# The first two units of a cross-attention are prepared inside the self-attention ahead of it

### Which function is being tuned?

```python
def _L0_attn_ref(x, Wq, bq, Wk, bk, Wv, bv, gamma, beta):      # 8 heads of 32, B, S, D = 4, 512, 256
    xn = (x - mu) * jax.lax.rsqrt(var + LN_EPS) * gamma + beta
    q, k = (xn @ Wq + bq), (xn @ Wk + bk)                      # split into heads
    v = (xn @ Wv + bv).reshape(B, S, H, D)
    p = jax.nn.softmax(scores, axis=-1)
    att = jnp.einsum('bhst,bhtd->bhsd', p, v)
    return att.reshape(S, B, D, H).sum(axis=-1).reshape(B, S, D)

def _L0_xattn_ref(x, c, Wq, Wk, Wv, Wo):                       # 16 heads of 64, context of 1024 rows
    q, k, v = x @ Wq, c @ Wk, c @ Wv                           # split into heads
    mask = jnp.all(c == 0, axis=-1)
    scores = jnp.where(mask, -jnp.inf, jnp.einsum('bhsd,bhdn->bhsn', q, k) * D ** -0.5)
    return jnp.einsum('bhsn,bhnd->bhsd', jax.nn.softmax(scores, axis=-1), v) @ Wo

x = _layernorm(x + _L0_attn_ref(x, ...))
x = _layernorm(x + _L0_xattn_ref(x, ctx_1024, ...))
...
```

### What does the change do?

Both stages now share some tiles and one set of semaphores; the cross-attention's preparing steps are moved to a class that both stages call. The self-attention calls them in its units 5 to 7 and its last two windows, brings the outputs of its unit 5 (the second half of batch 2) forward, and its last sum is made differently. The cross-attention starts at u = -1, without what is already made; the self-attention's last output (`aot` and what belongs to it) stands four windows later, measured from the first scores.

```diff
+            close = {(6, 3): [("mul", 5, 0)], (7, 1): [("ot", 5, 0), ("add", 5, 0), ("ot", 5, 1), ("add", 5, 1)],
+                     (7, 2): [("ot", 5, 2), ("add", 5, 2), ("ot", 5, 3), ("add", 5, 3)], (7, 3): [("st", 5, 0)], (8, 0): [("nr", 5, 0)],
+                     (8, 1): [("tp", 5, 0), ("tp", 5, 1)]}
+            early = {(5, 0): [("x.cs", 0, 0)], (5, 1): [("x.cs", 0, 1)], (5, 2): [("x.ws", 0, 1), ("x.ws", 0, 0), ("x.ind", 0, 0)],
+                     (5, 3): [("x.k", 0, 0)], (6, 0): [("x.k", 0, 1), ("x.qs", 0, 0)], (6, 1): [("x.mb", 0, 0), ("x.q", 0, 0)],
+                     (6, 2): [("x.mb", 0, 1), ("x.kb", 0, 0), ("x.v", 0, 0), ("x.max", 0, 0), ("x.max", 0, 1)],
+                     (6, 3): [("x.max", 0, 2), ("x.max", 0, 3), ("x.v", 0, 1), ("x.max", 0, 4), ("x.max", 0, 5)],
+                     (7, 0): [("x.ws", 1, 1), ("x.ws", 1, 0), ("x.max", 0, 6), ("x.max", 0, 7), ("x.k", 1, 0), ("x.max", 0, 8)],
+                     (7, 1): [("x.max", 0, 9), ("x.k", 1, 1), ("x.max", 0, 10), ("x.max", 0, 11)],
+                     (7, 2): [("x.max", 0, 12), ("x.q", 1, 0), ("x.max", 0, 13)],
+                     (7, 3): [("x.max", 0, 14), ("x.v", 1, 0), ("x.max", 0, 15), ("x.mq", 0, 0)],
+                     (8, 0): [("x.v", 1, 1), ("x.max", 1, 0), ("x.max", 1, 1), ("x.turn", 0, 0)],
+                     (8, 1): [("x.max", 1, 2), ("x.max", 1, 3)]}
...
-                return o
+                return o + close.get((u, t), []) + early.get((u, t), [])
...
                             pe.wait_ge(s["one"], 2)
-                            pe.wait_ge(s["add"], 6 * (v + 1))
+                            pe.wait_ge(s["add"], 6 * v + (6 if v < n - 1 else 2))
+                            pe.wait_ge(s["exp"], 8 * (v + 1))
+                            rest = [] if v < n - 1 else [8 * v + 4, 8 * v + 6]
                             for h in range(4):
-                                m = pe.e.matmul(bank[head(h), :], onef[:], A[h // 2][:, h % 2, :], start=True, stop=True)
+                                tiles = [A[h // 2]] + [Pt[(r + h // 2) % 6] for r in rest]
+                                for i, src in enumerate(tiles):
+                                    m = pe.e.matmul(bank[head(h), :], onef[:, 0:32], src[:, h % 2, :], start=i == 0, stop=i == len(tiles) - 1)
...
-                    if 0 < gt < n * T and gt % T > 0:
+                    if 0 < gt < n * T - 2 and gt % T > 0:
                         for pp in range(2):
...
-            before = {(-2, 3): [("arec", 7, 0)], (-1, 2): [("amul", 7, 0)], (0, 0): [("aot", 7, 0)], (0, 1): [("aot", 7, 1)],
-                      (0, 2): [("aot", 7, 2)], (0, 3): [("aot", 7, 3)], (1, 0): [("ast", 3, 0)], (1, 1): [("anr", 3, 0)],
-                      (1, 2): [("atp", 3, 0)], (1, 3): [("atp", 3, 1)]}
+            before = {(0, 1): [("arec", 7, 0)], (0, 3): [("amul", 7, 0)], (1, 0): [("aot", 7, 0)], (1, 1): [("aot", 7, 1)],
+                      (1, 2): [("aot", 7, 2)], (1, 3): [("aot", 7, 3)], (2, 0): [("ast", 3, 0)], (2, 1): [("anr", 3, 0)],
+                      (2, 2): [("atp", 3, 0)], (2, 3): [("atp", 3, 1)]}
+            done = [("ws", 1), ("cs", 0), ("qs", 0), ("ind", 0), ("mb", 0), ("kb", 0), ("k", 1), ("q", 1), ("v", 1), ("mq", 0), ("turn", 0)]
 
             def windows():
-                return [(u, t) for u in range(-3, n + 3) for t in range(T)]
+                return [(u, t) for u in range(-1, n + 3) for t in range(T)]
...
+                    if any(name == other and v <= last for other, last in done) or name == "max" and 16 * v + i < 20:
+                        continue
...
             def begin(e, clears=False):
+                e.wait_ge(begun["dev"], 8)
+                e.wait_ge(begun["ev"], 8)
+                e.wait_ge(begun["mul"], 7)
                 enter(e, 1, clears)
                 e.wait_ge(ln["xt"], 4 * 7)
```

More of the change, by code:

```diff
@@ L198, in dve_spread, with l0_attention @@
                 dve.e.tensor_tensor(xv, vw[:, :, gi, :], xv, ALU.add).then_inc(done, 1)
-        def l0_attention(c, w_x, cT_x, ax):
+        def l0_attention(c, w_x, cT_x, ax, X, xs, step):
             n, T, NBK, scale = 8, 4, 3, 32 ** -0.5
@@ L208, in l0_attention @@
                                       "den0 den1 dc0 dc1 dr0 dr1 rb0 rb1")
+            wv = sbuf(c, "a_wv", [P, 2, 8 * D])
+            bvb = sbuf(c, "a_bvb", [P, 8 * D])
+            xh = sbuf(c, "a_xh", [P, NT // 2, D])
+            K, Q = ([[sbuf(c, f"a_{r}2{j}", [P, S], F32R) for j in range(2)]] for r in "KQ")
+            wk = sbuf(c, "a_wk", [P, 2, D])
             wq = sbuf(c, "a_wq", [P, 2, D])
-            wk = sbuf(c, "a_wk", [P, 2, D])
+            F = [sbuf(c, f"a_F{i}", [P, S]) for i in range(3)]
             wvs = sbuf(c, "a_wvs", [P, 2, D])
@@ L213, in l0_attention @@
             cols = sbuf(c, "a_cols", [P, 4, 2])
[L214 to L219, removed]
+            K = [[sbuf(c, f"a_K{i}{j}", [P, S], F32R) for j in range(2)] for i in range(2)] + K
+            Q = [[sbuf(c, f"a_Q{i}{j}", [P, S], F32R) for j in range(2)] for i in range(2)] + Q
             V = [sbuf(c, f"a_V{i}", [P, 4, P]) for i in range(3)]
@@ L258, in side @@
                     v = u + du
-                    second = name in ("ot", "add", "st", "nr", "tp") and v % 2 == 0
+                    second = name in ("ot", "add", "st", "nr", "tp") and (v % 2 == 0 or v == 5) or name == "mul" and v == 5
                     later = v == n - 1 and name in ("rec", "mul", "ot", "add", "st", "nr", "tp")
@@ L281, in take @@
                     name, v, i = prev
-                    if name == "turn":
+                    if name[:2] == "x.":
+                        step.freed(pe, name[2:], v, i)
+                    elif name == "turn":
                         pe.wait_ge(s["nm"], v + 1)
@@ L337, in pe_prog @@
                         b, hg = v // 2, v % 2
-                        if name == "pv":
+                        if name[:2] == "x.":
+                            step.pe(pe, name[2:], v, j, take(pe, name, v, j) if (name, v, j) in ring.at else None)
+                        elif name == "pv":
                             values(pe, v * T + j - 1)
@@ L403, in act_prog @@
                         b, hg = v // 2, v % 2
-                        if name in ("k", "q"):
+                        if name[:2] == "x.":
+                            step.act(act, name[2:], v, j, ring.bank(name, v, j) if (name, v, j) in ring.at else None)
+                        elif name in ("k", "q"):
                             p = 2 * v + (0 if name == "k" else 1)
@@ L440, in dve_prog @@
                         b, hg = v // 2, v % 2
-                        if name == "max":
+                        if name[:2] == "x.":
+                            step.dve(dve, name[2:], v, j, ring.bank(name, v, j) if (name, v, j) in ring.at else None)
+                        elif name == "max":
                             qt, pp = j // 2, j % 2
@@ L537, in sp_prog @@
                             sp.e.dma_start(cT_x[:], a["ctxT"][0]).then_inc(xw["c0"], 16)
-            return pe_prog, act_prog, dve_prog, pool_prog, sp_prog
-        def l0_cross(c, cT0, w0, ax, rt):
+                            sp.e.dma_start(X["w1"][:], a["x_w"][1]).then_inc(xw["w1"], 16)
+                        elif name == "x.v" and j == 1:
+                            sp.wait_ge(xs["vm"], 2 * (v + 1))
+                            sp.wait_ge(xs["proj"], 3 * (v + 1))
+                            sp.e.dma_start((w_x, X["w1"])[v][:], a["x_w"][v + 2]).then_inc(xw[f"w{v}"], 16)
@@ new lines, in l0_attention, with over, freed, pe @@
+            return (pe_prog, act_prog, dve_prog, pool_prog, sp_prog), s
+        class XSteps:
+            def over(self, X, s, cT, w, K, Q, V, kb, mb, Mq, NM, NBK):
+                self.X, self.s, self.cT, self.w, self.K, self.Q, self.V = X, s, cT, w, K, Q, V
+                self.kb, self.mb, self.Mq, self.NM, self.NBK = kb, mb, Mq, NM, NBK
+            def freed(self, pe, name, v, i):
+                s = self.s
+                if name == "max":
+                    pe.wait_ge(s["red"], 16 * v + i + 1)
+                elif name == "turn":
+                    pe.wait_ge(s["nm"], v + 1)
+                elif name in ("k", "q"):
+                    pe.wait_ge(s["lo"], 3 * v + (i + 1 if name == "k" else 3))
+                elif name == "v":
+                    pe.wait_ge(s["vc"], 2 * v + i + 1)
+                elif name == "mb":
+                    pe.wait_ge(xw["mb"], 2 * (v // 8) + i + 1)
+                elif name == "kb":
+                    pe.wait_ge(xw["kb"], v // 8 + 1)
+            def pe(self, pe, name, v, j, bank):
+                s, X, b = self.s, self.X, v // 8
+                if name == "max":
+                    qt, half, h = j // 4, j // 2 % 2, j % 2
+                    pe.wait_ge(s["hi"], 3 * (v + 1))
+                    pe.e.matmul(bank, self.Q[v % self.NBK][0][slice(64 * h, 64 * h + 64), qt * P:(qt + 1) * P],
```

(164 more changed lines are left out.)

128 lines of the change are left out of this document (20 added, 108 removed).

### Where does the old version spend its time?

The page is one execution under the profiler, slowest core; times in us unless marked ns, Lnnn a source line. Parts: engine busy times, 40 slices in busy tenths (PEclk is TensorE's granted clock), DMA queues, the critical chain, the costliest instruction groups (busy, mean ns, idle before and its releaser), DMA issues.

```text
span 2681.3 us, 42001 instructions
## 1 busy us (share of the span) xinstructions
PE 2489.1 (93%) x15874; PEld 1641.2 (61%) x15878; DVE 1503.1 (56%) x3440; ACT 1310.4 (49%) x2050; POOL 1276.0 (48%) x890
## 2 busy tenths in 40 slices
PE   6986999999999999999699999777999999989997
PEld 3433565565566555655599999745433343468886
DVE  3553555555555555554644454456678777555556
ACT  3554444444444444444255555323487777743332
POOL 5775566666766666566133333352332322134443
PEclk9997999999999999999699999889699899989998
DMA  2001000000000000000689999410010000000000
GB/s 109 10 14 56 13 19 28 13 20 13 28 13 21 19 13 13 20 7 1 242 327 337 337 333 339 157 48 2 26 29 20 20 18 13 15 23 24 24 18 32
DMA packets 61370, 188.71 MB, mean 70 GB/s; under 512 B 22616, under 2 KB 36592, under 8 KB 50288
## 3 DMA queue, kind: packets, MB, share of 16 engines
q1 hardware_dynamic: 55280, 168.70, 17.8%
q0 software_dynamic: 3584, 9.84, 1.3%
q10 hardware_dynamic: 2304, 7.49, 0.7%
HBM read 173.80 MB, written 9.70 MB: 68 GB/s over the span
## 4 chain that ended last, share of the span: by engine, by line
PE 80%; DVE 7%; POOL 5%; issue 4%; ACT 4%; DMA 0%; POOLq 0%; ACTq 0%; DVEq 0%; SPq 0%
PE PS L1505 10%; PE PS L689 8%; PE PS L672 7%; PE PS L2117 6%; PE PS L720 6%; PE PS L1119 4%; PE PS L1134 4%; PE PS L730 4%; PE PS L1517 4%; PE PS L2105 3%; PE PS L704 3%; PE PS L1152 3%; PE PS L753 2%; PE PS L676 2%; PE PS L1164 2%
## 5 line engine op out<-in xcount | busy, mean ns | idle before, releaser
L953 POOL TENSOR_TENSOR x_A<-x_A,x_P 128x1024 f32<-128x1024 f32 x190 | 450.9, 2373 | 206.1 <-ACT x_P L800 192.1
L880 DVE CUSTOM_DVE_ANT_0 x_junk<-PS,x_mb 128x512 bf16<-128x512 f32 x512 | 331.0, 685 | 352.0 <-PE PS L704 351.8
L800 ACT ACTIVATE x_P<-PS,x_kb 128x1024 f32<-128x1024 f32 x256 | 272.1, 1112 | 224.6 <-PE PS L676 224.4
L1256 DVE TENSOR_REDUCE y_Mx<-PS 128x1 f32<-128x512 f32 x512 | 324.2, 684 | 100.8 <-PE PS L1152 98.9
L1206 ACT ACTIVATE y_P<-PS 128x1024 f32<-128x1024 f32 x256 | 257.3, 1025 | 97.0 <-PE PS L1134 94.5
L1505 PE MATMUL PS<-m_xt,m_w 128*128 128x128 f32 x2496 | 288.0, 277 | 0.6 <-issue 0.6
L1505 PEld LDWEIGHTS PS<-m_xt,m_w 128*128 128x128 f32 x2496 | 284.8, 193 | 0.9 <-issue 0.9
L689 PE MATMUL PS<-x_P,x_V 128*64 128x512 f32 x1024 | 247.1, 604 | 0.0
L672 PE MATMUL PS<-x_Q,x_K 64*128 64x512 f32 x1536 | 230.2, 403 | 0.0
L1731 POOL TENSOR_TENSOR m_hp<-m_h,m_hp 128x512 fp32r<-128x512 f32 x78 | 99.0, 1270 | 266.1 <-ACT m_hp L1595 266.1
L2117 PE MATMUL PS<-n_xp,n_wp 128*128 128x512 f32 x816 | 201.8, 397 | 4.3 <-POOL n_wp L2240 4.3
(11 more groups left out here) (332 smaller groups left out, 4492.1 us busy)
## 6 DMA issues: line engine op xcount, KB each, us to landing
m_w<-in_m_w SPq DMA_DIRECT2D x39, 2048.0 KB, 8.1
m_v<-in_m_w SPq DMA_DIRECT2D x39, 1024.0 KB, 10.0
x_w<-in_x_w SPq DMA_DIRECT2D x32, 384.0 KB, 3.0
ys<-m_yb SPq DMA_DIRECT2D x39, 128.0 KB, 9.6
n_wg<-in_n_w SPq DMA_DIRECT2D x17, 256.0 KB, 2.6
x_cT<-in_ctxT SPq DMA_DIRECT2D x4, 1024.0 KB, 5.2
y_c<-in_ctxT SPq DMA_DIRECT2D x6, 512.0 KB, 3.6
n_wd<-in_n_w SPq DMA_DIRECT2D x17, 128.0 KB, 2.3
```

Of the source, the lines that this page charges most:

```text
L800: act.e.activation(Pt[gt % 6][:], PS[:, 2 * i:2 * i + 2, :], ACT.Exp, bias=kb[u // 8 % 2][:, kt:kt + 1], scale=scale).then_inc(s["exp"], 1)
L880: dve.e.tensor_tensor_reduce(junk[j % 2][:], ring.bank("max", v, j), mb[b % 2][:, half * 512:half * 512 + 512], 1.0, -3e38, ALU.add, ALU.m ...
L953: pool.e.tensor_tensor(A[u % 2][:], Pt[(gt - 1) % 6][:] if kt == 1 else A[u % 2][:], Pt[gt % 6][:], ALU.add).then_inc(s["add"], 1)
L1256: dve.e.tensor_reduce(Mx[v % 2][:, h, qt, half:half + 1], ring.bank("max", v, j), AX.X, ALU.max).then_inc(s["red"], 1)
```

### How long did it take before?

| | us |
|---|---|
| median of three runs (2678.96 to 2684.1) | 2683.62 |
| the profiled execution | 2683.07 |
| its span | 2681.3 |
| TensorE busy (93% of the span) | 2489.1 |
| VectorE busy | 1503.1 |
| ScalarE busy | 1310.4 |
| GpSimd busy | 1276.0 |
| GpSimd's sums of the cross-attention's probabilities, 190 of 2373 ns | 450.9 |
| VectorE's maxima of the cross-attention, 512 of 685 ns | 331.0 |

### What did the forecast say?

TensorE's waits and low clock from 224 us to the first cross scores bound it; 80 us of work at 87% busy gives 92 us, first scores 26 us earlier, less 2: 24 us, so 2660 us, range 2648 to 2675.

### What happened to the run time?

The kernel now needs 0.63% less time.

The changed kernel takes 2664.06 us (median of four runs, 2660.71 to 2666.99); the kernel before took 2681.29 us beside it. The ratio is 0.9937, with an interval of 0.9924 to 0.995: faster by 13 to 20 us.

What follows compares the result with a forecast made beforehand.

Steps and rivals of the forecast that it cites:

- the prediction's main step: Between self-attention unit 5 and the first cross scores: all the preparation moves into units 5 to 7, where TensorE idles.
- every microsecond at the first scores lasts to the end, less 2 us: Behind 280 us TensorE is busy 116.2 of 120 us, so first scores 26 us earlier give 24 us.
- The 2 us: Taken off the 26 us for the drain at the border and longer waits in the first cross unit.
- TensorE would be busy for 87% of the stretch: Unit 5 to first cross scores: 87% busy, against 83% in units 5 to 7, makes the stretch 92 us.
- TensorE would have 80 us of work: TensorE's work in the stretch: 51.2 us, plus about 27 at full clock, plus about 2 for the last sum.
- The moved work was to shrink from 38 to 27 us at full clock: TensorE's 38.0 busy us between 224 us and the first cross scores, at clock 0.70, come to about 27.
- about 2 us for two more tiles: TensorE's added work in the self-attention's last sum, about 2 us.
- taking GpSimd's last sums off the chain is part of the gain: Before the first cross scores: GpSimd's last sums, 2.34 us each, leave the chain where TensorE waited 6.15 us for them.
- the clock would come back: Behind 224 us: the granted clock of 0.70 becomes full clock, so 38.0 us of TensorE work come to about 27.
- the added steps might make TensorE wait in order for VectorE: Between two attention windows: each added step makes TensorE wait, nine windows grow by 7 us each; slower by over 0.2%, 0.06.
- The case in which the kernel would have become slower: Nine windows grow by 7 us each, first scores at about 287 us, 2691 us in all; chance 0.06.

### Why was the prediction right, and where it was off?

The prediction was 2660 us, 24 us less than before; measured were 2664.06 us, 17 us less, inside the range of 2648 to 2675. "Stretch" is here the time from the first scores of the self-attention's unit 5 to the first scores of the cross-attention.

**What made the kernel faster: the preparation moved into the self-attention's windows.** With the preparation alone put back into the cross-attention, the rest of the change kept, the stretch took 113.3 us, against 97.3 us in the changed kernel and 116.8 us before, and the kernel was no faster than before (ratio 1.0006, 0.9982 to 1.0031). So 15.9 of the 19.4 us come from there. This was the prediction's main step, work moved to where TensorE idles: TensorE idled for 28.2 us of the old stretch and for 12.4 us of the new one.

**That every microsecond at the first scores lasts to the end, less 2 us: right up to the expert stage, but not for the reason given.** The first scores came 21.2 us earlier (279.34 to 258.12; 1.8 of these were there at unit 5 already, ahead of the first added step), the first expert matmul 19.5 us earlier. The 2 us were meant for the border between the stages and for the first cross unit. The wait at the border, 1.20 us, stands ahead of the first scores; of the 1.7 us lost behind them 0.6 are gone by the first output projection of the cross-attention (369.4 us before, 348.8 us after), and where the rest went is open. Behind the first expert matmul the two profiled runs differ by 3.4 us in unchanged code, as other runs do, and so the spans differ by 16.1 us.

**That TensorE would be busy for 87% of the stretch: right, with some luck.** It was for 84.95 of 97.34 us, which is 87.3%. The share had been set a little above the 83% of units 5 to 7 before, without a working of the waits, and the 12.4 us of idle time hold one wait of 3.83 us that was not priced; with the step that caused it made earlier the share was 90%.

**That TensorE would have 80 us of work: too low, and this is the step that failed.** It had 84.95 us, and at 87% the 5 us more of work are the 6 us by which the stretch was longer than forecast (97.3 against 254 - 162.58 = 91.4 us). Two terms were mis-sized. The moved work was to shrink from 38 to 27 us at full clock, by 11 us. With GpSimd's last sums put back, so that TensorE had the matmuls of the kernel before, it was busy for 80.68 us against 88.58 us: 7.9 us less. Full clock was not kept everywhere in the new place: at 222.94 us, behind a wait of 2.09 us, six matmuls of a projection took 2.90 us at a granted clock of 0.50, where the same six took 1.66 us at 1.00 from 231.33 us. The last sum was to cost "about 2 us for two more tiles"; it took 5.36 us where it took 1.07 us with GpSimd's adds back, 4.3 us more. The three tiles of one head go to the same 32 columns of the array, one behind the other; put in an order where four heads in four column groups follow each other, the same matmuls took 2.71 us. The Trainium skill, "TensorE: Matmul & The Clock Gate", Part 3 on packing small matmuls, says that matmuls whose outputs lie in distinct column groups can run at the same time; the two orders, 5.36 and 2.71 us, agree with it.

**That taking GpSimd's last sums off the chain is part of the gain: wrong.** With the sums back on GpSimd, and all else as changed, the stretch took 93.2 us, 4.1 us less than in the changed kernel, and TensorE waited 0.12 us for them. Before, GpSimd added without a break from 216.91 to 230.84 us behind unit 7's windows, which began 3.8 us apart. With the preparation in them they begin 7.2 us apart, GpSimd idles between its adds, and they end in time. The two halves of the change are not worth the sum of what each is worth alone.

**That the clock would come back: right in kind, smaller in effect.** The granted clock behind 224 us rose from 0.70 to 0.97. But with the old order and the clock raised from 0.62 and 0.73 to 1.00 and 0.90 by matmuls that compute nothing, the stretch fell by 2.8 us only, since TensorE then waited longer for VectorE and ScalarE, and the clock still fell to 0.65 for the last 5.6 us of matmuls for the values.

**That the added steps might make TensorE wait in order for VectorE: it happened once.** VectorE's comparison of the context with zero held unit 6's maxima up, and TensorE waited 3.83 us. With this step alone made one window earlier the wait was 0.53 us and the stretch 94.4 us. The case in which the kernel would have become slower, nine windows longer by 7 us each, did not come. Units 5 to 7 have twelve windows, not nine, and their starts moved apart by 2.0 us each (5.2 to 7.2 us).

Not settled is how much of the whole time each of the smaller terms is worth: they were read from the stretch, as the code behind it varies by more than they are. No run takes back the earlier output of batch 2 alone, so its share of the remaining 3.5 us is not shown.

### What carries over to other kernels?

Fill an engine's idle time with work of the next stage, and then look again at work that was moved to that engine to save it a wait: GpSimd's sums, late in the old kernel, were in time once the windows had grown, and making them on TensorE had become a cost of 4 us. Where several small matmuls accumulate into different column groups, let the groups follow each other and the tiles be the outer loop (2.71 us against 5.36). A step put beside other work should be priced by a row that shows it beside such work (the comparison took 3.40 us, not 1.22), and stand where the engine has time, not ahead of the maxima that the next scores wait for.

### What did the runs show of the hardware?

A step of VectorE from SBUF, the memory that holds the tiles, to SBUF took almost three times as long while GpSimd added in SBUF. VectorE's and GpSimd's timelines of the changed kernel:

```profile
182.11 3.10 DVE L683 TENSOR_TENSOR x_ws<-x_w,x_ws 128x256 fp32r<-128x256 f32 x2
185.14 3.40 DVE L712 TENSOR_SCALAR x_ind<-x_cT 128x2048 bf16<-128x2048 f32 x1
```
```profile
175.52 1.28 POOL L519 TENSOR_TENSOR a_Q<-a_F,a_Q 128x512 fp32r<-128x512 f32 x1 [5.78 <-ACT a_F L433]
176.75 5.68 POOL L510 TENSOR_TENSOR a_A<-a_P 128x1024 f32<-128x1024 f32 x2
182.38 10.68 POOL L510 TENSOR_TENSOR a_A<-a_A,a_P 128x1024 f32<-128x1024 f32 x4
```

And VectorE's timeline of the kernel before, where GpSimd is idle:

```profile
239.57 0.43 DVE L868 TENSOR_TENSOR x_ws<-x_w,x_ws 128x256 fp32r<-128x256 f32 x1 [11.38 <-ACT x_ws L812]
...
247.47 1.22 DVE L916 TENSOR_SCALAR x_ind<-x_cT 128x2048 bf16<-128x2048 f32 x1
```

The comparison took 3.40 us instead of 1.22, two weight splits together 3.10 us where one took 0.43 us, and GpSimd's adds were longer too: two took 5.68 us and four 10.68 us, where undisturbed two took 4.7 us and four 9.3 us. With the comparison one window earlier, before GpSimd's adds begin, it again took 1.22 us, and GpSimd's four adds 9.74 us. VectorE's maxima, which read PSUM, were no slower beside the adds: two took 2.34 us, and one alone 1.23 us. The Trainium skill, "SBUF — State Buffer", section "SBUF: two separate sides", says that a VectorE instruction with two SBUF inputs or in a mode that uses two ports shares a pair of ports with GpSimd, which one of the two holds for a whole instruction while the other is blocked. These rows agree: the splits have two SBUF inputs, the comparison's 2.2 us more are just under one of GpSimd's adds (2.34 us), and both engines lost time. In which mode the comparison ran, with its one input, no row shows.
